# Fills, first keys and maxima of the first attention layer in another order, and turned maxima in another PSUM bank

## What was changed

The zero fill of the padded values moves to the front of GpSimd's program. Of the three zero fills of the key ring, the one of set 1 moves from GpSimd to ScalarE (a copy of zeros), and the one of set 2 stays on GpSimd, behind the keep mask; each has a semaphore of its own. The two bf16 casts of VectorE move ahead of the masks. Group 0's keys are made in two column halves with the queries between them. On TensorE the fillers (12 for 7) and the first four row maxima go ahead of the value projections, and group 1's key projection stands after six row maxima instead of two; on VectorE group 1's keys are made after eight maxima instead of four. In the looped layers the turned maxima are written to bank F1 (7) instead of M0 (2).

```diff
--- before.py
+++ after.py
@@ -37,7 +37,7 @@
 MAXIMA0 = ((0, ALL), (1, LOWER), (1, UPPER), *((2, (j,)) for j in range(G0)), *((3, (j,)) for j in range(G0)))
 ROUNDS0 = len(MAXIMA0)
 LEAD0 = 1
-KEYS_AT = 4
+KEYS_AT = 8
 LAST_PLACE0 = NG * STEPS0 - 1
 ROUNDS_AT = ((1, 2, 3), (4, 5, 6), (7, 8), (9, 10), (), (11,))
 WEIGHTED_AT = (((), (), (0,), (1,), (2, 3), ()), ((), (0, 1), (2, 3), (), (), ()))
@@ -236,7 +236,9 @@
         wqk_loaded, wa_loaded = [sem(f"wqk_loaded{u}") for u in range(NG)], sem("wa_loaded")
         wvo_loaded = [sem("wvo_even_loaded"), sem("wvo_odd_loaded")]
         cross_loaded, ff_loaded, vec_loaded = sem("cross_loaded"), sem("ff_loaded"), sem("vec_loaded")
-        zeroed, zeroed_kz, zeroed_v = sem("zeroed"), sem("zeroed_kz"), sem("zeroed_v")
+        zeroed, zeroed_v = sem("zeroed"), sem("zeroed_v")
+        zeroed_kz = [sem(f"zeroed_kz{u}") for u in range(RING)]
+        first_half_keys = sem("first_half_keys")
         setup_done, ones_written = sem("setup_done"), sem("ones_written")
         dve_step, pad_written = sem("dve_step"), sem("pad_written")
         ln_var, ln_rstd, ln_xhat = sem("ln_var"), sem("ln_rstd"), sem("ln_xhat")
@@ -436,7 +438,8 @@
             def spread_keys(u):
 
                 sp.wait_ge(k0_done, u + 1)
-                sp.wait_ge(zeroed_kz, 1)
+                if u < RING:
+                    sp.wait_ge(zeroed_kz[u], 1)
                 if u >= RING:
                     sp.wait_ge(s0_exp, step0(u - RING + 1, 0))
                 for j in range(G0):
@@ -490,6 +493,7 @@
             pool.wait_ge(zeroed, 5)
             pool.memset(onehot[:, :].rearrange("p (j r) -> p j r", r=32)[:, :, ROW_MASK:ROW_MASK + 1], 1.0)\
                 .then_inc(setup_done, 1)
+            pool.memset(Vpad[:, :, :, :], 0.0).then_inc(zeroed_v, 1)
 
             def rstd_rows(nth_ln, done):
 
@@ -530,6 +534,7 @@
                                        ALU.mult)
                     ins = pool.tensor_tensor(kept_bias[:, t, :], r0[:, 0, :], kept.to_broadcast([128, C]), ALU.mult)
                 ins.then_inc(bias_kept, 1)
+                shifts(1)
                 pool.wait_ge(bias_kept, 1)
                 pool.wait_ge(v0_kept, 1)
                 for t in range(TB):
@@ -627,11 +632,9 @@
             for k in range(2):
                 rstd_rows(ln_nth(-1, ATTN, k), half_rows(k))
             shifts(0)
-            pool.memset(Vpad[:, :, :, :], 0.0).then_inc(zeroed_v, 1)
-            for u in range(1, RING):
-                pool.memset(KZ[:, u, :, :].bitcast(f32), 0.0).then_inc(zeroed_kz, 1)
+            pool.wait_ge(keep_done, 1)
+            pool.memset(KZ[:, 2, :, :].bitcast(f32), 0.0).then_inc(zeroed_kz[2], 1)
             values0()
-            shifts(1)
             pool.memset(ones_c[:, :], 1.0).then_inc(setup_done, 1)
             pool.memset(mcol[:, :, :], 0.0).then_inc(setup_done, 1)
             pool.memset(K2b[:, :, :], 0.0).then_inc(setup_done, 1)
@@ -663,6 +666,9 @@
             act.dma_start(em8[:, :], enc_mask).then_inc(masks_loaded, 16)
             act.wait_ge(zeroed, 1)
             act.activation(act_pad[:, :], mhalf[:, 0:1], ACT.Exp)
+            act.wait_ge(pad_written, 1)
+            act.activation(KZ[:, 1, :, :].rearrange("p j k -> p (j k)"), pool_pad[:, 0:1].to_broadcast([128, G0 * T]),
+                           ACT.Copy).then_inc(zeroed_kz[1], 1)
 
             def finish_half(nth_ln, k, bank, scale, bias, dst=hT, done=ln_hT):
                 act.wait_ge(ln_turned, nth_ln)
@@ -1031,15 +1037,16 @@
                 dve.scalar_tensor_tensor(out=KX0, in0=XH.bitcast(f32), scalar=sK, in1=Xt,
                                          op0=ALU.mult, op1=ALU.add).then_inc(k0_done, 1)
 
-            def first_keys():
+            def first_keys(half):
 
                 dve.wait_ge(k0_hi, 1)
-                dve.wait_ge(zeroed_kz, 1)
+                dve.wait_ge(zeroed_kz[0], 1)
+                cols = half_cols(half)
                 for j in range(G0):
                     own = slice(32 * j, 32 * j + 32)
-                    ins = dve.scalar_tensor_tensor(out=KZ[own, 0, j, :], in0=XH[own, :].bitcast(f32), scalar=sK[own, :],
-                                                   in1=Xt[own, :], op0=ALU.mult, op1=ALU.add)
-                ins.then_inc(k0_done, 1)
+                    ins = dve.scalar_tensor_tensor(out=KZ[own, 0, j, cols], in0=XH[own, cols].bitcast(f32),
+                                                   scalar=sK[own, :], in1=Xt[own, cols], op0=ALU.mult, op1=ALU.add)
+                ins.then_inc(k0_done if half == 1 else first_half_keys, 1)
 
             def first_queries():
                 dve.wait_ge(q0_hi, 1)
@@ -1242,7 +1249,7 @@
             def build_maxima(c):
                 dve.wait_ge(m_ready, c + 1)
                 dve.tensor_tensor(QM[0:D + TB, c % 2, :].rearrange("p (t q) -> p t q", t=TB),
-                                  ps[0:D + TB, M0, 0:128].unsqueeze(1).to_broadcast([D + TB, TB, 128]),
+                                  ps[0:D + TB, F1, 0:128].unsqueeze(1).to_broadcast([D + TB, TB, 128]),
                                   sel[0:D + TB, :].unsqueeze(2).to_broadcast([D + TB, TB, 128]), ALU.mult)\
                    .then_inc(m_built, 1)
 
@@ -1399,20 +1406,21 @@
                 dve.wait_ge(fo_ready, half_nth(n, 0))
                 add(F0).then_inc(ff_added, 1)
 
-            dve.memset(KZ[:, 0, :, :].bitcast(f32), 0.0).then_inc(zeroed_kz, 1)
+            dve.memset(KZ[:, 0, :, :].bitcast(f32), 0.0).then_inc(zeroed_kz[0], 1)
             dve.wait_ge(consts_loaded, 32)
             for k in range(2):
                 stats_of(half_rows(k), x, x_loaded[k], 16)
             for k in range(2):
                 normalise(ln_nth(-1, ATTN, k), half_rows(k))
+            dve.tensor_copy(ident_bf[:, :], ident).then_inc(bf_done, 1)
+            dve.tensor_copy(tri_bf[:, :], tri).then_inc(bf_done, 1)
             dve.wait_ge(masks_loaded, 32)
             dve.tensor_scalar(tmr, tm8, -BIG, None, ALU.mult).then_inc(masks_done, 1)
             dve.wait_ge(keep_loaded, 16)
             dve.tensor_scalar(keep[:, :], km8[:, :], -1.0, 1.0, ALU.mult, ALU.add).then_inc(keep_done, 1)
-            dve.tensor_copy(ident_bf[:, :], ident).then_inc(bf_done, 1)
-            dve.tensor_copy(tri_bf[:, :], tri).then_inc(bf_done, 1)
-            first_keys()
+            first_keys(0)
             first_queries()
+            first_keys(1)
             dve.wait_ge(zeroed, 5)
             for m in range(0, KEYS_AT):
                 maxima0(m)
@@ -1492,6 +1500,10 @@
                     pe.wait_ge(q0_done, u + 1)
                     if u >= 1:
                         pe.wait_ge(kz_done, 64 * u)
+                    else:
+                        pe.wait_ge(first_half_keys, 1)
+                if u == 0 and t == 2 and heads[0] == 0:
+                    pe.wait_ge(k0_done, 1)
                 if maxima_free(r) > 0:
                     pe.wait_ge(d0_max, maxima_free(r))
                 w, bank = (t + 1) * 128, maxima_bank(r)
@@ -1652,7 +1664,7 @@
 
             def turn_max(c):
                 pe.wait_ge(d_max, 4 * c + TB)
-                pe.transpose(ps[0:D + TB, M0, 0:128], mcol[:, :, :].rearrange("p e r -> p (e r)")[:, 0:D + TB], ident)\
+                pe.transpose(ps[0:D + TB, F1, 0:128], mcol[:, :, :].rearrange("p e r -> p (e r)")[:, 0:D + TB], ident)\
                   .then_inc(m_ready, 1)
 
             def scores(c, s):
@@ -2129,16 +2141,18 @@
             pe.wait_ge(ln_hT, 2)
             k_proj0(0)
             q_proj0(0)
+            idle_ones(M0 + 1, 12)
+            pe.wait_ge(bf_done, 2)
+            for m in range(0, 4):
+                row_max0(m)
             values0()
-            idle_ones(M0 + 1, 7)
-            pe.wait_ge(bf_done, 2)
-            for m in range(0, 2):
+            for m in range(4, 6):
                 row_max0(m)
             k_proj0(1)
-            for m in range(2, 6):
+            for m in range(6, 8):
                 row_max0(m)
             q_proj0(1)
-            for m in range(6, ROUNDS0):
+            for m in range(8, ROUNDS0):
                 row_max0(m)
             idle_ones(O_BANK, 6)
             turn_max0(0)
```

## The program it belongs to

```python
D_DEC, D_ENC, H, D_MLP = (128, 96, 16, 512)
HD = D_DEC // H
...
h = _layernorm(x, ln1_w, ln1_b)
qkv = (h @ qkv_w + qkv_b).reshape(B, T, 3, H, HD)
q, k, v = [qkv[:, :, i].transpose(0, 2, 1, 3) for i in range(3)]
attn = jnp.einsum('bhtd,bhsd->bhts', q, k) * scale
causal = jnp.triu(jnp.ones((T, T), bool), 1)
attn = jnp.where(causal[None, None], neg, attn)
attn = jnp.where(tgt_mask[:, None, None, :], neg, attn)
attn = jax.nn.softmax(attn, axis=-1)
sa = jnp.einsum('bhts,bhsd->bhtd', attn, v).transpose(0, 2, 1, 3).reshape(B, T, C)
x = x + sa @ proj_w + proj_b
...
x = _L1_xattn_ref(...)   # 16 heads of 64: attention, cross-attention, gated feed-forward
x = _L2_xattn_ref(...)
x = _L3_xattn_ref(...)
```

## Where the time went without the edit

| | |
|---|---|
| time, median of 3 runs | 486.83 us (485.2 to 486.85) |
| profiled execution, its own time | 488.97 us |
| its span, core 3, the slowest | 487.2 us |
| spans of the other seven cores | 478.7 to 481.8 us |
| mean granted clock, core 3 / the others | 0.979 / 0.986 to 0.992 |
| busy on core 3: PE, DVE, ACT, POOL | 445.6, 308.3, 242.2, 224.7 us |
| the chain that ended last, by engine | PE 64%, DVE 17%, ACT 6%, POOL 5%, issue 4%, DMA 3% |

### One profiled run, no edit

How to read it: one execution, slowest core, us unless ns; L and a number is a source line. 1 busy time by engine, 2 the same in 40 slices (tenths; PEclk the granted TensorE clock), 3 DMA queues, 4 the chain that set the end, 5 groups by cost and what they waited for, 6 DMA issues and landing times.

```text
span 487.2 us, 7557 instructions; the slowest of 8 cores (478.7 to 487.2 us)
## 1 busy us (share of the span) xinstructions
PE 445.6 (91%) x2846; PEld 287.5 (59%) x2846; DVE 308.3 (63%) x687; ACT 242.2 (50%) x406; POOL 224.7 (46%) x215
## 2 busy tenths in 40 slices
PE   6679999998899999999899899999999899999777
PEld 5445564687655444553578654444553578877655
DVE  5667763564777777752775877777752775777632
ACT  2326665254455566653154455566653154466622
POOL 5531335432155778888232255778888232100000
PEclk9598999989899999999999999999999999999999
DMA  2332720200440000002200340000000000200000
GB/s 48 124 97 52 185 92 1 87 0 17 145 143 0 1 0 2 2 0 88 80 8 2 92 141 1 0 1 1 1 0 2 1 0 2 66 0 2 1 0 7
DMA packets 11015, 18.20 MB, mean 37 GB/s; under 512 B 1379, under 2 KB 9284, under 8 KB 10308
## 3 DMA queue, kind: packets, MB, share of 16 engines
q1 hardware_dynamic: 10400, 17.46, 12.1%
q10 hardware_dynamic: 548, 0.26, 0.2%
q0 software_dynamic: 32, 0.00, 0.0%
HBM read 16.87 MB, written 0.07 MB: 35 GB/s over the span
## 4 chain that ended last, share of the span: by engine, by line
PE 64%; DVE 17%; ACT 6%; POOL 5%; issue 4%; DMA 3%; SPq 0%; ACTq 0%; DVEq 0%; POOLq 0%
PE ps L1691 10%; PE ps L1672 7%; PE ps L1649 3%; DVE mcol L1240 2%; PE ps L1711 2%; PE ps L1526 2%; PE ps L1576 2%; PE ps L1903 2%; POOL Psum L598 2%; PE ps L1885 2%; PE ps L1927 2%; PE ps L1464 2%; PE ps L2031 2%; PE ps L2017 2%; PE ps L1499 2%
## 5 line engine op out<-in xcount | busy, mean ns | idle before, releaser
L840 ACT ACTIVATE room<-ps 128x1024 f32<-128x1024 f32 x64 | 65.6, 1025 | 64.9 <-PE ps L1678 33.3
L1240 DVE TENSOR_REDUCE mcol<-ps 128x2 f32<-128x1024 f32 x64 | 77.7, 1222 | 28.1 <-PE ps L1649 27.3
L497 POOL TENSOR_TENSOR rstd<-veps,mhalf 128x2 f32<-128x2 f32 (+1 forms) x22 | 15.3, 694 | 122.5 <-DVE veps L1015 122.3
L598 POOL TENSOR_TENSOR Psum<-Psum,room 128x1024 f32<-128x1024 f32 x28 | 66.7, 2381 | 2.0
L1691 PE MATMUL ps<-room,V 128*64 128x512 f32 x256 | 62.4, 606 | 0.0
L594 POOL TENSOR_TENSOR Psum<-room 128x1024 f32<-128x1024 f32 x16 | 38.1, 2382 | 38.8 <-PE ps L1711 19.5
L1672 PE MATMUL ps<-QK,KD 64*128 64x512 f32 x192 | 34.0, 431 | 1.6 <-ACT room L840 1.3
L1672 PE MATMUL ps<-QK 64*128 64x512 f32 x192 | 34.5, 409 | 0.9 <-ACT Um L753 0.9
L1464 PE MATMUL ps<-ones_r 128*128 128x512 f32 x106 | 32.0, 441 | 1.1 <-POOL ones_r L481 1.1
L1691 PEld LDWEIGHTS ps<-room,V 128*64 128x64 f32 x256 | 15.3, 136 | 28.5 <-issue 25.5
L1649 PE MATMUL ps<-QK 64*128 64x512 f32 x128 | 27.9, 437 | 4.2 <-DVE QM L1244 2.5
(11 more groups left out here) (271 smaller groups left out, 1013.1 us busy)
## 6 DMA issues: line engine op xcount, KB each, us to landing
wraw<-in_w_attn SPq DMA_DIRECT2D x3, 1024.0 KB, 6.2
wx<-in_w_cross SPq DMA_DIRECT2D x3, 1024.0 KB, 8.8
wc<-in_w_ctx SPq DMA_DIRECT2D x3, 768.0 KB, 5.8
wf<-in_w_ff SPq DMA_DIRECT2D x3, 768.0 KB, 6.1
wvo_even<-in_w_attn SPq DMA_DIRECT2D x2, 1024.0 KB, 6.9
room<-in_w_attn SPq DMA_DIRECT2D x1, 1024.0 KB, 6.1
wf<-in_w SPq DMA_DIRECT2D x1, 768.0 KB, 5.6
QK<-hTl SPq DMA_DIRECT2D x12, 64.0 KB, 2.0
```

The source lines that it names most:

```text
L598: pool.tensor_tensor(Psum[:, :, :], Psum[:, :, :], Pt[:, c % 2, s, :, :], ALU.add)\
L840: act.activation(Pt[:, c % 2, s, :, :], ps[:, S0:S0 + 2, :], ACT.Exp, scale=SCALE).then_inc(s_exp, 1)
L1240: dve.tensor_reduce(mcol[:, :, t], ps[:, bank:bank + 2, :], X, ALU.max, negate=True).then_inc(d_max, 1)
```

## Measured

New time over old: 0.9953, so close to no change.

Each version was timed 20 times: 485.86 us before, 483.16 us after (medians). The ratio is 0.9953, with a 95% interval of 0.9935 to 0.997; three of the 20 executions of before were in a slower state (509.7 to 539.2 us), and all ratios compare fast executions alone. Timed again on another chip the whole change took 482.62 us against 485.99 us, 0.9939 (0.9914 to 0.9964). So it is 2.3 to 3.4 us faster; 4.8 us was forecast.

A forecast was written before the change was run, and what follows sets the result against it. One long dependent chain headed by the first layer's start-up, timed by the slowest core, was taken as the bound. Earlier second-group keys (4 to 5 us late core, 1.5 to 2.5 others) and a partly shrinking lag: 4.8 us less, 482.0 us, range 478.5 to 485.5.

The forecast's parts named there:

- The stall by GpSimd's fills: First layer's start-up, late core: VectorE's mask conversion ended with GpSimd's key ring fills; about 5.2 us of stall should go.
- Maxima ahead of the value projections hide the weights: First layer, TensorE: four row maxima go ahead of value projections held by their weights; core 6 sat 5.84 us before maxima.
- The floor that was named: First layer, TensorE: value projections can't start before 18.4 us, and the second group's key projection stands behind them.
- The estimate for the second group's keys: First layer: key making at about 24 us, 4 to 5 us earlier on the late core, 1.5 to 2.5 on others.
- crediting the slowest core with a late start: Start-up acts on the common chain and the late core; its remaining lag of some 3 us should shrink in part.
- the turned maxima in bank F1 or M0: Looped layers: moving the turned maxima to another bank leaves every wait in place; counted 0.
- The way to the other side: Second group's keys delayed to the eighth maximum: longer spread wait, TensorE's clock drops, 489 us; slower given 0.05.

## Afterwards

### Why it got faster as forecast, and why by less than 4.8 us

**The main cause of the measured gain** is that two parts work together. The moved fills make the first layer's keys early on every core; with keys early, TensorE's new order (four row maxima ahead of the value projections) hides when the value weights land. With the moved fills, masks and casts alone the kernel took 485.34 us against 485.62 us before (ratio 0.999, 0.9961 to 1.002): the average core ended 1.9 us earlier, the slowest hardly at all. With the new order alone it took 488.97 us (1.0082, slower); with both and the old bank 481.54 us (0.9932) on the same chip. Either part alone leaves cores behind. With the fills alone one core began its first real scores at 35.0 us: TensorE sat 4.48 us waiting for the weights, came out of it at 0.58 of full clock, and later waited 2.77 us for the spread of the second group's keys. With the order alone five of eight began at 33.3 to 36.4 us because VectorE had been stalled. With both, all eight began at 28.4 to 29.3 us, where before they had begun at 30.5 to 36.8 us. In four more executions of kernels with both parts 31 of 32 cores began at 27.9 to 30.5 us; the one left, at 33.6 us, had waited 4.30 us for its input x, which the change doesn't touch. What each piece inside the two parts is worth was not measured. For the division of the first group's keys no row shows a gain: its halves take VectorE 1.95 and 2.44 us where the undivided keys had taken 3.02 us on a core without a stall, and the first maxima wait behind the second half.

**The stall by GpSimd's fills, 5.2 us on the late core: right, and broader than said.** The late core is core 3 of the profile before, the slowest there. The prediction read that its mask conversion of 5.63 us in place of 0.42 us would go; it takes 0.41 us after. It named the mask conversion only. The stall hits whichever short operation VectorE has reached when the fills run. In the profile before it is also the normalisation on two cores, here core 5 and core 4, and the keep mask on three others, here core 0:

```profile
6.92 5.57 DVE L1023 TENSOR_SCALAR xhat<-x,mv,rstd 128x128 f32<-128x128 f32 x2 [0.34 <-POOL rstd L497]
8.80 3.54 POOL L632 MEMSET QK<- 128x2048 f32 x2
```

```profile
7.27 3.77 DVE L1023 TENSOR_SCALAR xhat<-x,mv,rstd 128x128 f32<-128x128 f32 x2 [0.34 <-POOL rstd L497]
10.96 2.10 DVE L1409 TENSOR_SCALAR K_step<-K_step 1x512 bf16<-1x512 uint8 x1
```

```profile
9.21 3.06 DVE L1411 TENSOR_SCALAR keep<-km 128x4 f32<-128x4 uint8 x1 [1.23 <-DMA km<-in_tgt_mask]
10.45 3.70 POOL L632 MEMSET QK<- 128x2048 f32 x2
```

On two of the three the first keys moved some 3 us back, still within the wait for the value weights. The Trainium skill, "SBUF — State Buffer", section "SBUF: two separate sides", says that GpSimd and a VectorE operation in a two-port mode take a shared port pair as an exclusive lock. The trace agrees that VectorE is shut out altogether: on the late core its operation ended at 15.84 us, GpSimd's last fill at 15.57 us. By the same section the lock is held for one instruction. On four of the six stalled cores VectorE did not get in between three fills in a row, which goes beyond that, and the measurement decides; on the other two it got in between the second and the third (its operation ended at 12.27 us on core 0, where the third fill started at 12.2 us), and on core 4 the next operation then took 2.10 us beside the third fill.

**Maxima ahead of the value projections hide the weights: right for cores whose keys are early.** On the ordinary cores key making for the second group was forecast 1.5 to 2.5 us earlier. In the two profiles it is 2.5 us earlier on the average of the seven other cores (25.9 to 23.4 us), the upper end of the forecast, and their first scores start 3.0 us earlier (31.9 to 28.9 us).

**The floor that was named is not the one that binds.** The prediction said that the value projections can't start before 18.4 us, when their weights land. That is the arrival on one core: over the eight cores before it was 14.3 to 18.4 us, after 12.9 to 16.6 us. On the slowest core after the projections start at 18.09 us, but behind the fourth row maximum, which waited for the second half of the keys (17.7 us); the weights had landed by 14.68 us, as the load is issued earlier too (7.36 us against 10.16 us). The estimate for the second group's keys, 24 us, came out at 23.0 to 23.7 us because two different bounds happened to lie close together: that it came true is luck.

**The step that failed: crediting the slowest core with a late start.** The forecast took the profiled execution of before, where the late core stood 5.4 us above all others, as what sets the time, and gave the change part of that lag on top of the common gain. The late core did gain: its second group's keys moved from 28.39 to 23.01 us, 5.4 us where 4 to 5 were forecast, and its first scores from 36.8 to 28.4 us, as the wait for the spread of those keys shrank too (2.42 to 1.03 us). But that lag was one execution's. Over the 47 timed executions of the kernel before with spans on record the slowest core stood a median of 2.6 us above the middle one, and over 60 of kernels with both parts it stood 2.5 us above it too; session by session it was 2.5 and 2.6 us before, 1.5 to 3.4 us with both parts. So the lag stayed, and it is not made at the start alone. With the change, two cores of one execution both began their scores at 28.6 us and ended at 477.8 and 480.4 us, and their whole distance arose between 80 and 100 us, where one was granted a clock of 1.00 and the other 0.83. Over the 160 core spans of the 20 executions timed after the change (483.16 us), span and mean granted clock go together with a correlation of -0.94. These later dips come with the change too, so a slowest core remains, and the time falls by about what the average core gains: 3.4 us beside 3.2 us (mean of the core spans) in the timing of 485.99 against 482.62 us, and 2.7 us in the one of 485.86 against 483.16 us. The forecast of 482.0 us was nearer to the measured 483.16 us than its 4.8 us were to 2.7 us, and that is luck as well: the three executions that it started from had a median of 486.83 us, 1.0 us above that of the 20.

**Little of the start-up gain is lost on the way.** Mean first scores moved by 3.7 us (32.54 to 28.85) in the profiled executions, the mean of the core spans over the timed ones by 3.2 us. The two suspects for giving it back are cleared: the turned maxima in bank F1 or M0, side by side, gave 482.62 and 482.47 us with the same mean core span of 477.9 us, and the second group's keys after four maxima in place of eight gave 481.63 us beside 481.54 us.

**The way to the other side**, a longer wait for the spread keys at a falling clock, did not happen: the wait for the spread was 1.0 to 1.2 us on all cores after (2.42 us before on the late core), and the granted clock is 1.00 over the first 40 us where it had been 0.83 on that core and 0.91 on four others. In other executions of kernels with both parts single cores did wait up to 2.65 us for the spread, two of them at 0.91 from 20 to 40 us; why one transfer then lands late is not shown. Why the clock dips in the first tail on some cores and not on others stays open too; no run here tried it.

### What to carry to other kernels

A reordering that hides the arrival of a load is worth what it hides only on cores where the other input is early; measure it together with the part that makes that input early, since here one alone was even and the other 0.8% slower, and the pair 0.5 to 0.8% faster. When the metric is the slowest of eight cores, read the spread from several executions before you credit a change with mending the slowest one: one profile's late core may be a draw. Keep GpSimd fills out of the stretch in which VectorE's short conversions and normalisations sit on the path, or give one to ScalarE.

### What the runs showed of the hardware that was not expected

- GpSimd zero fills of 128x2048 f32 (about 1.8 us each) stall VectorE's fp32 normalisation and small mask conversions, on tiles that the fills don't touch. In nine of eleven such stalls (the kernel before and the one with the new order alone) the operation ended only behind the last of three fills in a row, 5.39 to 5.63 us for work of 0.15 to 0.60 us; in two it got in between the second and the third (3.06 and 3.77 us). The two casts queued behind a stalled keep mask ended within 0.2 us of it, so whether a cast is held too is not shown. The layer norm's statistics were not held: beside the moved fill of the padded values (3.51 to 5.32 us) two of them took the same 0.48 us as without it.
- ScalarE wrote the same 128x2048 zeros in 1.89 us, nearly as fast as GpSimd (1.81 us), and VectorE's statistics beside it were not held.
- When GpSimd's fills begin depends on when a small weight load lands (6.9 to 10.2 us over the cores before), so the same program stalls a different operation on each core: the normalisation, the conversion of the target mask, the keep mask, or none (cores 6 and 7).
- One of the four 64 KB transfers that spread a group's keys can land late: 4.8 us on the late core before and 5.1 us on the late core with the fills alone, where their median was 2.2 us, and TensorE waited 2.42 and 2.77 us for it.
